# Graph network and expert kernel: three weight loads moved from ScalarE's queue to SyncE's, and VectorE's first steps in another order

## Chip, core and metric

The kernel runs on one core of a Trainium2 chip. The metric is device time in microseconds (us), from one launch to its end; lower is better. The engines are TensorE (PE; PEld is its weight load), VectorE (DVE), ScalarE (ACT), GpSimd (POOL) and SyncE (SP). SP computes nothing: it only issues transfers. A row whose engine ends in q (SPq, ACTq) is that engine's sequencer issuing a DMA.

## The reference, cut to what matters

Eight batches of 1024 tokens with 128 features are normalised and go through a graph network of five layers that shares one gated recurrent cell. Then a mixture of two of eight experts follows, which the change does not touch.

```python
A = (adj != 0).astype(x.dtype)                      # 8 x 1024 x 1024
h = layernorm(x)
for l in range(5):
    m = jnp.einsum('bnd,de->bne', h, weight[l])
    agg = jnp.einsum('bij,bid->bjd', A, m)
    gi, gh = agg @ w_ih.T + b_ih, h @ w_hh.T + b_hh
    r = sigmoid(i_r + h_r); z = sigmoid(i_z + h_z)
    n = tanh(i_n + r * h_n)
    h = (1.0 - z) * n + z * h
x = x + h * mask
```

## The kernel before

The eight batches are worked in four pairs; the two batches of a pair are called lanes, and each lane has two halves of 512 tokens. The state is kept features by tokens (`hT`), and also tokens by features for the aggregation. Every operand of a large product is split into a rounded part and a rest (`nat_hi` and `nat_lo`, `agg_hi` and `agg_lo`, `w_cur` with both): ACT rounds, DVE subtracts, PE multiplies. The layer's weight and the input side of the cell are multiplied into one matrix ahead of time (`combine(n)`, from `w_T` and `w_ihT`), so aggregation comes first: `agg = A h`, then the gates.

Order is written out by hand on each engine, and semaphores tie the engines together. What matters here is the piece ahead of the loops:

- SP loads the first batch's tokens in two halves (`x_half_loaded`), then the adjacency of the first two batches in 16 units of 512 KB (`first_loaded[u]`). Units 0 and 1 go to `a_raw`, units 2 to 5 to `a_next`, 6 and 7 to `xbuf`, 8 to `z_nat`, 9 to `hT`. The second batch's tokens (`xn[1]`) are loaded ahead of unit 4. Units from 10 on reuse a place and first wait until DVE has compared the unit that lay there.
- ACT loads the weights of the input side (`w_ih_nat`), of the five layers (`w_nat`) and of the state's side (`w_hh_nat`), then the mask and the two biases. The biases are loaded one value per descriptor.
- DVE computes the tokens' statistics. POOL makes the inverse deviation of each half (`inverse_deviation`). DVE normalises (`first_norm(h)`), forms the rest of the rounded tokens (`tokens_lo(lane, h)`, behind ACT's `new_x_tokens`) and turns each adjacency unit into zeros and ones (`compare_own(u)`).
- PE first turns `w_ih_nat`, then `w_nat`, then the first half of the tokens (`x_to_features(0, 0)`). It then multiplies unit 0, combines layer 0, multiplies unit 1, turns the second half and `w_hh_nat`, and goes on with units 2 and 3. `aggregate_units` waits for `nat_ready` (from `tokens_lo`) and for the compared unit.

PE's order here:

```python
pe.wait_ge(w_ih_loaded, 16)    # three transposes of w_ih_nat
pe.wait_ge(w_nat_loaded, 16)   # five transposes of w_nat
pe.wait_ge(x_normed, 1)
x_to_features(0, 0)
aggregate_units(0, 0, 1, range(0, 1))
```

Of the kernel before, what the change touches and what calls it, by code (L numbers as in the profile page):

```python
# [13 lines left out]
P = 128  # L14
# [10 lines left out]
def exact(ap):  # L25

    return ap.bitcast(F32)


def build_gnn_ffn(nc, x, adj, nodemask, gnn_w, w_ih, w_hh, b_ih, b_hh, Wr, br, W1, b1, W2, b2, gamma, beta, out):  # L30
    B, N, D = x.shape
    LAYERS = gnn_w.shape[0]
    E, _, F = W1.shape
    KB = N // P
    HW = N // 2
# [17 lines left out]
    def batch(t, b):  # L53

        return t.rearrange("b (k p) d -> b p k d", p=P)[b]
# [3 lines left out]
    with ExitStack() as whole:  # L59
# [27 lines left out]
        def detach(eng):  # L87


            eng.sem_inc(waits_passed, 1)  # L90
# [37 lines left out]
        with ExitStack() as phase1:  # L128
# [28 lines left out]
            w_ih_nat, w_hh_nat = w_gru_nat[:, 0], w_gru_nat[:, 1]  # L157
            w_nat, w_T = sb("w_nat", [P, LAYERS, D]), sb("w_T", [P, LAYERS, D])
# [9 lines left out]
            def first_tile(u):  # L168

                return first_a[u if u < FIRST else 2 + (u - FIRST)]  # L170

            def first_parts(u):

                return u // KB, u // (KB // 2) % 2, u % (KB // 2)
# [4 lines left out]
            w_ih_loaded, w_hh_loaded, w_nat_loaded = sem("w_ih_loaded"), sem("w_hh_loaded"), sem("w_nat_loaded")  # L179
# [34 lines left out]
            def wait_unit(eng, u):  # L214

                by_dve, by_pool = units_before(u)
                if u in POOL_UNITS:
                    eng.wait_ge(pool_compared, by_pool)
                else:
                    eng.wait_ge(a_compared, by_dve)  # L220

            with ExitStack() as stage1:
# [23 lines left out]
                def half(h):  # L246
                    return slice(h * HW, (h + 1) * HW)

                def hblocks(h):
                    return slice(h * HK, (h + 1) * HK)  # L250
# [8 lines left out]
                @block.sync  # L259
                def _(sp):  # L260
                    def chunk(p, l, q):

                        c = CHUNKS * (p + 1) + SLOTS * (l - 1) + q
                        sp.wait_ge(a_compared, c - 1)
                        sp.dma_start(a_raw[:, q % 2], adj_rows[bass.ds(c * P, P), :]).then_inc(a_raw_loaded[q % 2], 16)

                    def weights(lane, layer, slots_done):
                        sp.wait_ge(z_mm, slots_done)
                        sp.dma_start(exact(w_cur[lane][:]), wc_dram[layer]).then_inc(w_cur_loaded[lane], 16)

                    def pair(p, last):
                        if not last:
                            for lane in range(2):
                                sp.wait_ge(hT_ready[lane], 2 * LAYERS * p + 2)
                                detach(sp)
                                sp.wait_ge(nat_ready, S_PAIR * p + 2 + 2 * lane)
                                sp.dma_start(xn[lane][:], batch(x, 2 * p + 2 + lane)).then_inc(xn_loaded[lane], 16)
                        weights(0, 1, S_PAIR * p + 2)
                        with sp.Fori(1, LAST) as l:
                            if not last:  # L280
                                chunk(p, l, 0)
                                chunk(p, l, 1)
                            weights(1, l, S_PAIR * p + SLOTS * l)
                            if not last:
                                chunk(p, l, 2)
                                chunk(p, l, 3)
                            weights(0, l + 1, S_PAIR * p + SLOTS * l + 2)
                        if not last:
                            chunk(p, LAST, 0)
                            chunk(p, LAST, 1)  # L290
                        weights(1, LAST, S_PAIR * p + SLOTS * LAST)
                        if not last:
                            chunk(p, LAST, 2)
                            chunk(p, LAST, 3)
                            weights(0, 0, S_PAIR * p + SLOTS * LAST + 2)
                            weights(1, 0, S_PAIR * (p + 1))

                    for h in range(2):
                        sp.dma_start(xn[0][:, hblocks(h), :], batch(x, 0)[:, hblocks(h), :]).then_inc(x_half_loaded[h], 16)
                    for u in range(FIRST_UNITS):  # L300
                        lane, h, j = first_parts(u)
                        if u >= FIRST:
                            wait_unit(sp, 2 + (u - FIRST))
                        if u == HK:
                            sp.dma_start(xn[1][:], batch(x, 1)).then_inc(x_second_loaded, 16)
                        sp.dma_start(first_tile(u).rearrange("p (k n) -> p k n", n=HW),
                                     adj[lane, 2 * j * P:(2 * j + 2) * P, half(h)].rearrange("(k p) n -> p k n", p=P)).then_inc(first_loaded[u], 16)
                    for dst, src in ((Wr_sb[:], Wr), (br_row[:], br.rearrange("(o e) -> o e", o=1)), (b1_sb[:], b1), (b2_sb[:], b2),
                                     (gb_row[:, 0, :], gamma.rearrange("(o d) -> o d", o=1)),
                                     (gb_row[:, 1, :], beta.rearrange("(o d) -> o d", o=1))):  # L310
                        sp.dma_start(dst, src).then_inc(params_loaded, 16)
                    sp.wait_ge(wc0_split, 1)
                    sp.dma_start(wc_dram[0], exact(w_cur[0][:])).then_inc(wc_stored, 16)
                    for n in range(1, LAYERS):
                        sp.wait_ge(wc_split, n)
                        sp.dma_start(wc_dram[n], wc_stage[n][:, :]).then_inc(wc_stored, 16)
                    sp.wait_ge(wc_stored, 16 * LAYERS)
                    with sp.Fori(0, PAIRS - 1) as p:
                        pair(p, False)
                    pair(PAIRS - 1, True)  # L320
                    for lane in range(2):
                        sp.wait_ge(x1_done, 4 * (PAIRS - 1) + 2 * lane + 2)
                        sp.dma_start(batch(x1_dram, B - 2 + lane), xbuf[lane][:]).then_inc(x_last_stored, 16)
                    sp.wait_ge(x_last_stored, 32)
# [288 lines left out]
                def _(act):  # L613
# [99 lines left out]

                    act.wait_ge(consts_ready, 4)
                    nc.scalar.activation(warm[:], ones[0:1, 0:1], ACT.Sigmoid)
                    act.dma_start(w_ih_nat, w_ih.rearrange("(g p) d -> p g d", p=P)).then_inc(w_ih_loaded, 16)
                    act.dma_start(w_nat[:], gnn_w.rearrange("l d e -> d l e")).then_inc(w_nat_loaded, 16)
                    act.dma_start(w_hh_nat, w_hh.rearrange("(g p) d -> p g d", p=P)).then_inc(w_hh_loaded, 16)
                    act.dma_start(mask_nat[:], nodemask.rearrange("b (k p) -> (b k) p", p=P)).then_inc(mask_loaded, 16)
                    with nc.allow_non_contiguous_dma(reason="384 bias values, one per partition"):  # L720
                        act.dma_start(bias_ih[:], b_ih.rearrange("(g p) -> p g", p=P)).then_inc(bias_loaded, 16)
# [55 lines left out]
                def _(dve):  # L777
                    def new_x_tokens(lane, h):
                        nc.vector.tensor_tensor(nat_lo[lane][:, hblocks(h), :], xn[lane][:, hblocks(h), :],
                                                exact(nat_hi[lane][:, hblocks(h), :]), ALU.subtract).then_inc(nat_ready, 1)  # L780
# [110 lines left out]
                    def first_norm(h):  # L891
                        for k in range(h * HK, (h + 1) * HK):
                            ins = nc.vector.tensor_scalar(xn[0][:, k, :], xn[0][:, k, :], mv1[0][:, k, 0:1], x_half_rstd[:, k:k + 1],
                                                          ALU.subtract, ALU.mult)
                        ins.then_inc(x_normed, 1)

                    def tokens_lo(lane, h):
                        dve.wait_ge(nat_hi_done, 2 * lane + h + 1)
                        new_x_tokens(lane, h)
# [6 lines left out]
                    def compare_own(*units):  # L906
                        for u in units:
                            if u not in POOL_UNITS:
                                compare_unit(dve, u, a_compared)
# [31 lines left out]
                    token_stats(dve, HK, xn[0][:, hblocks(1), :], stat6[:, hblocks(1), :], mv1[0][:, hblocks(1), :], stats_step, 1, stats_done)  # L941
                    dve.wait_ge(first_rstd, 2)
                    first_norm(0)
                    compare_own(0)
                    tokens_lo(0, 0)
                    dve.wait_ge(norm_step, 2)
                    first_norm(1)
                    dve.sem_inc(ln1_done[0], 1)
                    compare_own(1)
                    first_features_lo(0)  # L950
                    tokens_lo(0, 1)
                    compare_own(2)
                    dve.wait_ge(wc0_hi_done, 1)
                    nc.vector.tensor_tensor(w_cur[0][:, G:2 * G], ps_wc[0][:, 0:G], exact(w_cur[0][:, 0:G]), ALU.subtract).then_inc(wc0_split, 1)
# [592 lines left out]
```

## Time and profile before

| what | value |
|---|---|
| median of 3 runs | 863.22 us (862.91 to 864.37) |
| the profiled execution's own time | 863.95 us |
| its span, first to last instruction | 862.3 us |
| PE busy over the span | 798.5 us, 93% |
| DVE busy over the span | 659.9 us, 77% |
| first instruction of PE | 7.62 us |

The span is 1.65 us shorter than the profiled execution's time; the rest lies around it. A busy share is an average over stages. The first 26 us of the span are the stage that the change touches, and its waits are to be read from the rows of that stretch.

### The profile page before, as it was taken

The page shows a single profiled execution, that of the slowest core. Times are in us where ns is not written, and L with a number is a line of the kernel's source. Part 1 is how long each engine was busy: PE and PEld are TensorE (multiplying, and loading weights), DVE is VectorE, ACT ScalarE, POOL GpSimd, SP SyncE. Part 2 cuts the span into 40 slices and gives each one's busy share as a digit, 9 for nine tenths or more (in the row PEclk, how much of TensorE's full clock was granted, in tenths as well). Part 3 has the DMA queues.
Part 4 walks back from the last instruction along what each step waited for, and adds up shares of the span by engine and source line. Part 5 has one row for each costly group of instructions (what it writes and reads, how often), then busy time and mean ns, then how long its engine had stood idle before and what let it go on. Part 6 is the DMA issues. An engine that isn't in the chain of part 4 may idle for free. (4 is left out here: it accounts for less than half of the span.)

```text
span 862.3 us, 12679 instructions
## 1 busy us (share of the span) xinstructions
PE 798.5 (93%) x3711; PEld 651.0 (75%) x3711; DVE 659.9 (77%) x1388; ACT 461.0 (53%) x729; POOL 291.4 (34%) x298
## 2 busy tenths in 40 slices
PE   4989999999999999999999999999999978887783
PEld 3778888887788888887888888888888867665662
DVE  4978767778976776888777778866666666899897
ACT  2634444486344445863444468544444328988872
POOL 1546000006870000089500002830000043788886
PEclk9999999999999999999999999999999967999997
DMA  9662223222612223225222231221001028464433
GB/s 296 250 186 86 70 89 108 69 92 68 207 67 91 98 78 116 61 91 164 91 88 88 91 109 43 91 68 37 18 18 36 1 73 236 140 182 139 122 89 95
DMA packets 75440, 89.30 MB, mean 104 GB/s; under 512 B 4420, under 2 KB 57110, under 8 KB 75414
## 3 DMA queue, kind: packets, MB, share of 16 engines
q1 hardware_dynamic: 70198, 77.76, 28.4%
q0 software_dynamic: 2880, 10.49, 4.0%
q10 hardware_dynamic: 2336, 0.76, 0.4%
q8 instruction: 11, 0.18, 0.1%
q14 instruction: 15, 0.12, 0.0%
HBM read 74.44 MB, written 14.55 MB: 103 GB/s over the span
## 5 line engine op out<-in xcount | busy, mean ns | idle before, releaser
L423 PE MATMUL ps_agg<-a_mat,nat_hi 128*128 128x512 f32 x608 | 237.8, 391 | 0.0
L423 PE MATMUL ps_agg<-a_mat,nat_lo 128*128 128x512 f32 x608 | 236.7, 389 | 0.0
L423 PEld LDWEIGHTS ps_agg<-a_mat,nat_hi 128*128 128x128 f32 x608 | 114.2, 188 | 23.6
L423 PEld LDWEIGHTS ps_agg<-a_mat,nat_lo 128*128 128x128 f32 x608 | 114.2, 188 | 23.5
L829 DVE SCALAR_TENSOR_TENSOR cand<-ps_hn,bias_hh,cand 128x512 f32<-128x512 f32 x78 | 58.5, 750 | 73.4 <-ACT cand L634 72.9
L665 ACT ACTIVATE hT_hi<-hT 128x512 fp32r<-128x512 f32 x62 | 39.2, 632 | 140.0 <-DVE hT L871 140.0
L333 POOL DMA_DIRECT2D x_dram<-xbuf x6 | 5.6, 940 | 315.0 <-DVE xbuf L795 315.0
L650 ACT ACTIVATE cand<-cand,bias_ih 128x512 f32<-128x512 f32 x78 | 56.6, 725 | 91.4 <-DVE cand L832 91.4
L634 ACT ACTIVATE cand<-ps_r,bias_rz 128x512 f32<-128x512 f32 x78 | 53.7, 688 | 81.0 <-PE ps_r L441 80.1
L879 DVE TENSOR_TENSOR hT_lo<-hT,hT_hi 128x512 fp32r<-128x512 f32 x62 | 45.3, 731 | 43.4 <-ACT hT_hi L665 43.4
L441 PE MATMUL ps_in<-agg_hi,w_cur 128*128 128x512 f32 x160 | 69.5, 434 | 0.0
L441 PE MATMUL ps_r<-hT_hi,w_hhT 128*128 128x512 f32 x160 | 62.5, 391 | 2.9 <-DVE agg_lo L913 2.9
L821 DVE TENSOR_TENSOR agg_lo<-ps_agg,agg_hi 128x512 fp32r<-128x512 f32 x77 | 52.8, 686 | 14.9 <-ACT agg_hi L632 14.3
L441 PE MATMUL ps_z<-hT_hi,w_hhT 128*128 128x512 f32 x160 | 63.1, 394 | 0.0
L441 PE MATMUL ps_z<-agg_hi,w_cur 128*128 128x512 f32 x160 | 62.8, 393 | 0.0
L441 PE MATMUL ps_r<-agg_hi,w_cur 128*128 128x512 f32 x160 | 62.6, 391 | 0.0
L441 PE MATMUL ps_hn<-hT_hi,w_hhT 128*128 128x512 f32 x160 | 62.3, 389 | 0.0
L869 DVE TENSOR_TENSOR gate_z<-gate_z,diff 128x512 f32<-128x512 f32 x78 | 54.7, 701 | 8.2
L832 DVE TENSOR_TENSOR cand<-ps_in,cand 128x512 f32<-128x512 f32 x78 | 54.0, 692 | 8.4 <-PE ps_in L441 0.5
L871 DVE TENSOR_TENSOR hT<-cand,gate_z 128x512 f32<-128x512 f32 x78 | 55.2, 708 | 2.7
L866 DVE TENSOR_TENSOR diff<-hT,cand 128x512 f32<-128x512 f32 x78 | 53.8, 690 | 2.9 <-ACT cand L650 2.9
L411 PE MATMUL ps_t<-ident,hT 128*128 128x128 f32 x320 | 48.5, 274 | 7.6 <-DVE hT L871 6.4
(235 smaller groups left out, 1815.4 us busy)
## 6 DMA issues: line engine op xcount, KB each, us to landing
a_raw<-in_adj_dram SPq DMA_DIRECT2D x50, 512.0 KB, 3.4
w_cur<-wc_dram SPq DMA_DIRECT2D x38, 384.0 KB, 3.7
a_next<-in_adj_dram SPq DMA_DIRECT2D x8, 512.0 KB, 9.4
xbuf<-in_x_dram POOLq DMA_DIRECT2D x8, 512.0 KB, 4.6
z_in<-z_dram SPq DMA_DIRECT2D x8, 512.0 KB, 4.3
w_raw<-in_L_ffn_W_dram SPq DMA_DIRECT2D x32, 128.0 KB, 2.3
z_res<-z_dram SPq DMA_DIRECT2D x8, 512.0 KB, 4.6
x_res<-x_dram SPq DMA_DIRECT2D x8, 512.0 KB, 5.8
```

The lines of the kernel that those rows point to most:

```text
L411: tr = nc.tensor.transpose(ps_t[h][:, k * P:(k + 1) * P], hT[lane][:, h * HW + k * P:h * HW + (k + 1) * P], ident[:])
L423: mm = nc.tensor.matmul(ps_agg[h][:], part[lane][:, k, :], a_mat[lane][:, k, half(h)], start=(k == 0 and part is nat_hi), stop=(k == KB - ...
L441: mm = nc.tensor.matmul(ps[:], a, b, start=(n == 0), stop=(n == len(terms) - 1))
L634: nc.scalar.activation(cand[h][:], ps_r[:], ACT.Sigmoid, bias=bias_rz[:, 0:1]).then_inc(r_act, 1)
L650: nc.scalar.activation(cand[h][:], cand[h][:], ACT.Tanh, bias=bias_ih[:, 2:3]).then_inc(n_act, 1)
L821: nc.vector.tensor_tensor(agg_lo[1 - h][:], ps_agg[1 - h][:], exact(agg_hi[1 - h][:]), ALU.subtract).then_inc(agg_split, 1)
L829: nc.vector.scalar_tensor_tensor(cand[h][:], ps_hn[:], bias_hh[:, 2:3], cand[h][:], ALU.add, ALU.mult).then_inc(cand_done, 1)
L832: nc.vector.tensor_tensor(cand[h][:], ps_in[:], cand[h][:], ALU.add).then_inc(pre_done, 1)
L866: nc.vector.tensor_tensor(diff[:], hT[lane][:, half(h)], cand[h][:], ALU.subtract).then_inc(diff_done, 1)
L869: nc.vector.tensor_tensor(gate_z[h][:], gate_z[h][:], diff[:], ALU.mult).then_inc(zd_done, 1)
L871: nc.vector.tensor_tensor(hT[lane][:, half(h)], cand[h][:], gate_z[h][:], ALU.add).then_inc(h_done, 1)
L879: nc.vector.tensor_tensor(hT_lo[lane][:, half(h)], hT[lane][:, half(h)], exact(hT_hi[lane][:, half(h)]), ALU.subtract).then_inc(hT_ready[l ...
```

## The change

The loads of `w_ih_nat` and `w_nat` leave ACT's queue and stand on SP's, behind the tokens of the first batch and ahead of the adjacency. The load of `w_hh_nat` stands on SP's queue ahead of unit 2. Mask and biases stay with ACT. On DVE both token halves are normalised before the first comparison, and both `tokens_lo` stand ahead of a comparison where they stood behind one.

```diff
@@ SP
                     for h in range(2):
                         sp.dma_start(xn[0][:, hblocks(h), :], batch(x, 0)[:, hblocks(h), :]).then_inc(x_half_loaded[h], 16)
+                    sp.dma_start(w_ih_nat, w_ih.rearrange("(g p) d -> p g d", p=P)).then_inc(w_ih_loaded, 16)
+                    sp.dma_start(w_nat[:], gnn_w.rearrange("l d e -> d l e")).then_inc(w_nat_loaded, 16)
                     for u in range(FIRST_UNITS):
                         lane, h, j = first_parts(u)
+                        if u == 2:
+                            sp.dma_start(w_hh_nat, w_hh.rearrange("(g p) d -> p g d", p=P)).then_inc(w_hh_loaded, 16)
@@ ACT
                     nc.scalar.activation(warm[:], ones[0:1, 0:1], ACT.Sigmoid)
-                    act.dma_start(w_ih_nat, w_ih.rearrange("(g p) d -> p g d", p=P)).then_inc(w_ih_loaded, 16)
-                    act.dma_start(w_nat[:], gnn_w.rearrange("l d e -> d l e")).then_inc(w_nat_loaded, 16)
-                    act.dma_start(w_hh_nat, w_hh.rearrange("(g p) d -> p g d", p=P)).then_inc(w_hh_loaded, 16)
@@ DVE
                     first_norm(0)
-                    compare_own(0)
-                    tokens_lo(0, 0)
                     dve.wait_ge(norm_step, 2)
                     first_norm(1)
                     dve.sem_inc(ln1_done[0], 1)
+                    tokens_lo(0, 0)
+                    compare_own(0)
+                    tokens_lo(0, 1)
                     compare_own(1)
                     first_features_lo(0)
-                    tokens_lo(0, 1)
                     compare_own(2)
```

On SP, the transfers from the first tokens on, before the change (`w_gru_nat` holds both `w_ih_nat` and `w_hh_nat`; `xn` of 128x4x128 is a half of the first batch's tokens, of 128x8x128 the second batch's):

```order
L299 DMA xn<-in_x_dram 128x4x128 x2
L306 DMA a_raw<-in_adj_dram 128x2x512 x2
L306 DMA a_next<-in_adj_dram 128x2x512 x2
L305 DMA xn<-in_x_dram 128x8x128
L306 DMA a_next<-in_adj_dram 128x2x512 x2
```

The same place of the changed kernel:

```order
L299 DMA xn<-in_x_dram 128x4x128 x2
L300 DMA w_gru_nat<-in_L_gnn_w_ih_dram 128x3x128
L301 DMA w_nat<-in_L_gnn_weight_dram 128x5x128
L310 DMA a_raw<-in_adj_dram 128x2x512 x2
L305 DMA w_gru_nat<-in_L_gnn_w_hh_dram 128x3x128
L310 DMA a_next<-in_adj_dram 128x2x512 x2
L309 DMA xn<-in_x_dram 128x8x128
```

Two transfers now stand ahead of units 0 and 1, and a third ahead of unit 2.

On DVE, from the statistics of the second token half on, before the change (`a_mat` is a comparison's result, `nat_lo` that of `tokens_lo`, `hT_lo` that of `first_features_lo`):

```order
L97 BN_STATS stat<-xn 128x6 x4
L102 BN_AGGR mv_0<-stat 128x2 x4
L893 TENSOR_SCALAR xn<-xn,mv_0,x_half_rstd 128x128 x4
L207 TENSOR_SCALAR a_mat<-a_raw 128x2x512
L779 TENSOR_TENSOR nat_lo<-xn,nat_hi 128x512
L893 TENSOR_SCALAR xn<-xn,mv_0,x_half_rstd 128x128 x4
L207 TENSOR_SCALAR a_mat<-a_raw 128x2x512
L903 TENSOR_TENSOR hT_lo<-ps_t,hT_hi 128x512
L779 TENSOR_TENSOR nat_lo<-xn,nat_hi 128x512
L207 TENSOR_SCALAR a_mat<-a_next 128x2x512
```

The same place of the changed kernel:

```order
L97 BN_STATS stat<-xn 128x6 x4
L102 BN_AGGR mv_0<-stat 128x2 x4
L894 TENSOR_SCALAR xn<-xn,mv_0,x_half_rstd 128x128 x8
L780 TENSOR_TENSOR nat_lo<-xn,nat_hi 128x512
L207 TENSOR_SCALAR a_mat<-a_raw 128x2x512
L780 TENSOR_TENSOR nat_lo<-xn,nat_hi 128x512
L207 TENSOR_SCALAR a_mat<-a_raw 128x2x512
L904 TENSOR_TENSOR hT_lo<-ps_t,hT_hi 128x512
L207 TENSOR_SCALAR a_mat<-a_next 128x2x512
```

The instructions are the same ones. The second normalisation has moved ahead of comparison 0, and each `nat_lo` ahead of a comparison that it stood behind.

## Rows read from the trace of the kernel before

**Rows 1.** Instructions in order of time, PE: start, duration, engine, line, what, idle before

```profile
7.62 0.87 PE L536 MATMUL ps_in<-ident,w_gru_nat 128*128 128x128 f32 x3 [7.62 <-DMA w_gru_nat<-in_L_gnn_w_ih_dram]
...
12.84 1.12 PE L540 MATMUL ps_r<-ident,w_nat 128*128 128x128 f32 x4 [4.35 <-DMA w_nat<-in_L_gnn_weight_dram]
...
14.68 0.78 PE L528 MATMUL ps_agg<-a_mat,nat_hi 128*128 128x512 f32 x1
15.25 0.63 PE L528 MATMUL ps_agg<-a_mat,nat_lo 128*128 128x512 f32 x1
15.68 0.63 PE L528 MATMUL ps_agg<-a_mat,nat_hi 128*128 128x512 f32 x1
...
18.18 0.40 PE L528 MATMUL ps_agg<-a_mat,nat_lo 128*128 128x512 f32 x1
18.41 0.40 PE L528 MATMUL ps_agg<-a_mat,nat_hi 128*128 128x512 f32 x1
...
19.31 0.49 PE L552 MATMUL ps_z<-ident,w_gru_nat 128*128 128x128 f32 x3
```

**Rows 2.** PE in three stretches: us, busy (instructions), granted clock, DMA share, GB/s

```profile
25.55:48.00 22.45, 21.98 (x99) 1.00 0.51 182
48.00:260.00 212.00, 207.64 (x968) 1.00 0.33 107
...
716.00:720.00 4.00, 4.00 (x13) 0.50 0.90 259
```

**Rows 3.** Instructions in order of time, DVE

```profile
4.05 0.87 DVE L97 BATCH_NORM_STATS2 stat<-xn 128x6 f32<-128x128 f32 x4 [4.05 <-DMA xn<-in_x_dram]
...
7.04 1.11 DVE L893 TENSOR_SCALAR xn<-xn,mv,x_half_rstd 128x128 f32<-128x128 f32 x4 [0.30 <-POOL x_half_rstd L112]
9.98 0.69 DVE L207 TENSOR_SCALAR a_mat<-a_raw 128x1024 fp32r<-128x1024 f32 x1 [1.83 <-DMA a_raw<-in_adj_dram]
10.59 0.69 DVE L779 TENSOR_TENSOR nat_lo<-xn,nat_hi 128x512 fp32r<-128x512 f32 x1
...
22.42 1.64 DVE L97 BATCH_NORM_STATS2 stat<-xn 128x6 f32<-128x128 f32 x8
```

**Rows 4.** Instructions in order of time, ACT

```profile
8.53 0.49 ACT L724 ACTIVATE w_ihT<-ps_in 128x384 f32<-128x384 f32 x1 [6.08 <-PE ps_in L536]
...
15.55 0.62 ACT L615 ACTIVATE nat_hi<-xn 128x512 fp32r<-128x512 f32 x1
```

**Rows 5.** Instructions in order of time, POOL

```profile
7.30 1.04 POOL L112 TENSOR_TENSOR x_half_rstd<-x_half_rstd,neg_half 128x4 f32<-128x4 f32 x1
```

**Rows 6.** Second batch's tokens: SP's issue of the load, and issue to landing

```profile
4.09 2.00 SPq L305 DMA_DIRECT2D xn<-in_x_dram  x1
...
xn<-in_x_dram SPq DMA_DIRECT2D x1, 512.0 KB, 13.7
```

**Rows 7.** DMA queues from 0 to 3.3 us (q1 SP, q10 ACT): packets, MB, share

```profile
q1 hardware_dynamic: 493, 0.25, 27.1%
```

**Rows 8.** DMA queues from 3 to 3.5 us

```profile
q1 hardware_dynamic: 348, 0.17, 114.8%
```

**Rows 9.** DMA queues from 0 to 7.3 us

```profile
q1 hardware_dynamic: 1283, 0.97, 45.9%
q10 hardware_dynamic: 668, 0.33, 16.7%
```

**Rows 10.** DMA queues from 8 to 8.5 us

```profile
q1 hardware_dynamic: 75, 0.15, 77.2%
q10 hardware_dynamic: 78, 0.04, 26.4%
```

**Rows 11.** DMA queues from 12.5 to 13.5 us

```profile
q1 hardware_dynamic: 369, 0.27, 89.8%
q10 hardware_dynamic: 349, 0.03, 30.6%
```

**Rows 12.** DMA queues from 17 to 22 us

```profile
q1 hardware_dynamic: 1004, 1.93, 105.0%
```

## The prediction, made blind

> **What bounds the kernel now.** I read the table of stretches first, for PE. From 25.55 to 48 us PE is busy 21.98 of 22.45 us, and from 48 to 260 us 207.64 of 212 [rows 2]. So once it runs, PE is the bound and the rest of the kernel hangs on when it gets going. Time taken out ahead of its steady run should come off the end one for one. Next I read PE in order of time. It turns `w_ih_nat` at 7.62, then stands idle 4.35 us until `w_nat` lands at 12.84, and multiplies unit 0 from 14.68 [rows 1]. What else unit 0 needs is there earlier: the comparison of unit 0 starts at 9.98, when its transfer lands, and `nat_lo` follows at 10.59 [rows 3], so both are done by 11.3. The wait that ends last in the opening is the one for `w_nat`. It lies 1.84 us ahead of unit 0 (14.68 - 12.84).
>
> Why it lands late is in the DMA queues. From 8 to 8.5 us SP's queue moved 75 packets and ACT's 78, yet SP's carried 0.15 MB and ACT's 0.04 [rows 10]. The two queues take turns by packet. An adjacency packet is 2 KB and one of a weight 512 B, so the weights got about a fifth of the bytes.
>
> **The three loads.** `w_ih_nat` is 384 packets of 512 B, `w_nat` 640, `w_hh_nat` 384; a token half is 512. In the new order 1024 token packets and 1024 weight packets stand ahead of unit 0 on one queue. ACT's queue now begins with the mask (64 packets) and the biases (768 of a few bytes each), which take turns with them: 832 more.
>
> Rates: small packets alone went at 348 in half a microsecond [rows 8]; with biases in the mix 369 + 349 = 718 in one microsecond [rows 11]. So a bias packet costs the same turn as one of 512 B, and I take 700 per us. Adjacency packets went at 1004 / 5 = 201 per us [rows 12], so a unit of 256 takes 1.3 us. By 3.3 us 493 were moved [rows 7], some 284 by 3.0.
>
> Lower bound of unit 0's landing: (2048 + 832 - 284) / 700 = 3.7, so 6.7; plus 1.3, so 8.0. From the last packet to the landing it takes 0.7 at best: the first token half's 512 packets are through at about 3.33 and DVE starts at 4.05 [rows 3, 7]. That gives 8.7.
> Upper bound: by 7.3 us SP had moved 1283 packets, which is the tokens and unit 0, and ACT 668 [rows 9]; unit 0 landed at 9.98, 2.7 later. In the place of those 668 there are now 1024 + 832 = 1856, so 1188 more, or 1.7 us: it lands at 11.7. With half of the biases behind it (384 / 700 = 0.55) it is 11.1. I take 11.0, close to the upper bound, because that one contains whatever slows the start of this very transfer: by the rates alone its last packet was due at 3.0 + (1951 - 256 - 284) / 700 + 1.3 = 6.3, not 7.3.
>
> `w_nat` goes through at 6.7, or at 7.7 with that one microsecond. With 0.7 to 2.7 of landing it is there between 7.4 and 10.4; I take 9.1. PE could then begin unit 0 at 9.1 + 1.84 = 10.9 (bounds 9.2 and 12.3).
>
> The Trainium skill's page "DMA: Bandwidth & Descriptors", section "Issuing engines are not separate DMA queues", says that transfers issued by different engines run on the same 16 DMA engines and that issuing from another one saves only the sequencer's issue time. By that rule alone the move would be worth about nothing. The trace agrees on the shared engines: the two queues' shares are 77.2 and 26.4% together [rows 10]. What the rule leaves open is order, and that is what moves here.
>
> **DVE's new order.** Same instructions, no cost by themselves. The second half's inverse deviation is done at 7.30 + 1.04 = 8.34 [rows 5], the second normalisation (1.11 [rows 3]) by 9.5, `nat_lo` starts then and holds DVE 0.61 (9.98 to 10.59 [rows 3]), and comparison 0 can start at 10.1 and end at 10.8. That is the floor of unit 0's start. It is hidden here by the wait for the transfer: comparison 0 starts at 11.0 and ends at 11.7. Without that cover the normalisation would cost 1.1. In the old order with `w_nat` early, `nat_lo` would end 0.6 behind the comparison; this is what the reorder itself gives.
> Comparison 1 now stands behind the second `nat_lo`, which waits for ACT's `nat_hi`, at 15.55 or 2.71 behind `w_nat` before [rows 1, 4]. It ends at `w_nat` + 2.71 + 0.62 + 0.61 + 0.69 = `w_nat` + 4.6. PE wants unit 1 3.1 behind the start of unit 0 (one product of 0.43 ahead of 18.18), so never ahead of `w_nat` + 1.84 + 3.1 = + 4.9. Hidden, by 0.3 at the least.
>
> **What comes after.** Unit 1 lands at 11.0 + 1.3 = 12.3, wanted at about 14. `w_hh_nat` lands 0.55 later, 12.9, wanted at 19.31 - 3.0 = 16.3 [rows 1]; unit 2 at 14.2, wanted at 16.8. The second batch's tokens landed at 4.09 + 13.7 = 17.8 [rows 6]; the bytes ahead of them are the same set, and they are wanted at 22.42 - 3.0 = 19.4 [rows 3]. SP issues three DMAs more, some 0.5 each, under a backlog of packets. ACT issues three fewer, ahead of a wait for PE that ended at 8.53 [rows 4]; nothing is gained there.
>
> **PE's rate.** Products of 512 columns followed one another at 0.43 us at 15.25 and 15.68, and at 0.23 at 18.18 and 18.41 [rows 1]. These are the two levels, 1.2 and 2.4 GHz, though the profile's clock column reads 1.00 from the start. The full rate was there 3.5 us behind the start of unit 0. If that holds again, the shift costs nothing. If the full rate comes only at 18.18 as before, the 1.13 us of work up to the transposes of `w_hh_nat` doubles and the next 0.7 us run at half: a loss of 1.1 + 0.35, say 1.5. PE also works earlier now, on `w_nat`. I take 0.4.
>
> **Sum.** Unit 0 starts at 11.7 in the place of 14.68: -3.0. Rate: +0.4. Together -2.6. The profiled execution took 863.95, so 861.35; it lies 0.73 above the median of 863.22, which becomes 860.6. Its own bounds: start at 10.8 and no loss, -3.9; start at 12.3 and 1.4 lost, -1.0.
>
> **Rivals.**
> - *PE stays at half rate.* The idle time between the new transposes and unit 0 (some 10.9 to 11.7) may delay the full rate to the old instant. For: only one continuous start is in the trace. Against: the gap is short beside the 4.35 of before. Gain 3.0 - 1.5: 861.7.
> - *The move doesn't do what it says.* The weights land with the bytes, whichever queue carries them, and unit 0 pays for what `w_nat` gains. Against: the packet counts [rows 9, 10]. Unit 0 would land at 14.0: 863.2.
> - *The opening flows freely.* No slow start, the DVE chain is the floor: start at 10.8, -3.9, 859.3.
> - *Slower: SP's queue is held.* The issue of the second tokens took 2.00 us where others take 0.5 [rows 6]. With 2048 packets issued ahead of unit 0, that hold could come three times (unit 0, `w_hh_nat`, `xn[1]`), and the tokens would land at 17.8 + 6 = 23.8 where 19.4 is wanted. DVE's statistics stand ahead of `agg_lo` and the comparisons of units 4 to 6, and PE waits for these. It decides from 22.0 on (19.4 + 2.6); at 23.8 it is 1.8 slower, 865.0. Against: the engines have a full backlog while SP is held.
>
> **Chances.** Forecast, gains of 1.8 to 3.6: 0.60. Half rate: 0.20. No effect: 0.05. Free flow: 0.10. Held queue: 0.05. No change means within 0.2% (1.7 us), about what a measurement of this kernel can tell. Faster: 0.60 + 0.10 = 0.70; same: 0.20 + 0.05 = 0.25; slower 0.05. Another stretch at half rate lies at 716 to 720 us with PE fully busy [rows 2], and the three runs span 1.46 us; I add a little for that. Range 859.0 to 862.4: it leaves out the no-effect and slower cases and the tails.
>
> **What would show it.** `w_nat` landing at 8 to 10 where it was 12.84; comparison 0 waiting for its transfer until about 11; unit 0 at 11.7; 0.23 us between products by about 15.5; the steady run of PE 2.6 earlier than 25.55 and a span shorter by the same. It is wrong if unit 0 starts beyond 13, if products still go at 0.43 us past 17, or if the shift is there at 48 us and gone at the end.

## The result, and the profile after

The changed kernel took 859.41 us in the median of 6 runs (859.06 to 861.08), the kernel before 863.14 (862.63 to 864.37, 6 runs). The ratio is 0.996, with a 95% interval of 0.9948 to 0.9972: some 3.7 us faster. The forecast was 860.6, 2.6 faster, with a range of 859.0 to 862.4.

The profiled execution took 859.19 us, its span is 857.5. PE in order of time in the changed kernel, to be held against [rows 1]:

```profile
6.47 0.87 PE L540 MATMUL ps_in<-ident,w_gru_nat 128*128 128x128 f32 x3 [6.47 <-DMA w_gru_nat<-in_L_gnn_w_ih_dram]
8.34 1.11 PE L544 MATMUL ps_r<-ident,w_nat 128*128 128x128 f32 x4 [0.99 <-DMA w_nat<-in_L_gnn_weight_dram]
...
10.64 0.76 PE L532 MATMUL ps_agg<-a_mat,nat_hi 128*128 128x512 f32 x1
11.20 0.63 PE L532 MATMUL ps_agg<-a_mat,nat_lo 128*128 128x512 f32 x1
11.63 0.63 PE L532 MATMUL ps_agg<-a_mat,nat_hi 128*128 128x512 f32 x1
...
14.12 0.39 PE L532 MATMUL ps_agg<-a_mat,nat_lo 128*128 128x512 f32 x1
14.35 0.39 PE L532 MATMUL ps_agg<-a_mat,nat_hi 128*128 128x512 f32 x1
...
15.24 0.49 PE L556 MATMUL ps_z<-ident,w_gru_nat 128*128 128x128 f32 x3
...
21.47 0.50 PE L445 MATMUL ps_r<-hT_hi,w_hhT 128*128 128x512 f32 x1 [1.06 <-DVE agg_lo L914]
```

`w_nat` is there at 8.34 in the place of 12.84, and PE waits 0.99 us for it instead of 4.35. Unit 0 starts at 10.64, 4.04 earlier. The first gates (`ps_r`) start at 21.47, where they started at 25.55 before: 4.08 earlier.

DVE and POOL at the same place, against [rows 3, 5]:

```profile
3.85 0.87 DVE L97 BATCH_NORM_STATS2 stat<-xn 128x6 f32<-128x128 f32 x4 [3.85 <-DMA xn<-in_x_dram]
...
8.17 1.12 DVE L894 TENSOR_SCALAR xn<-xn,mv,x_half_rstd 128x128 f32<-128x128 f32 x4 [0.23 <-POOL x_half_rstd L112]
9.20 0.68 DVE L780 TENSOR_TENSOR nat_lo<-xn,nat_hi 128x512 fp32r<-128x512 f32 x1
9.80 0.69 DVE L207 TENSOR_SCALAR a_mat<-a_raw 128x1024 fp32r<-128x1024 f32 x1
11.70 0.69 DVE L780 TENSOR_TENSOR nat_lo<-xn,nat_hi 128x512 fp32r<-128x512 f32 x1 [1.21 <-ACT nat_hi L619]
12.31 0.68 DVE L207 TENSOR_SCALAR a_mat<-a_raw 128x1024 fp32r<-128x1024 f32 x1
...
18.35 1.64 DVE L97 BATCH_NORM_STATS2 stat<-xn 128x6 f32<-128x128 f32 x8
```

Comparison 0 starts at 9.80 with no idle time ahead of it. Before, DVE stood idle 1.83 us for this transfer. So the transfer no longer ends last; the chain of two normalisations and `nat_lo` does. Unit 0 had been issued at 3.16 and took 6.4 to land (the minimum below, of units 0 and 1), so it was there at about 9.56:

```profile
3.16 1.04 SPq L310 DMA_DIRECT2D a_raw<-in_adj_dram  x2
...
DMA to landing us min/median/max: 6.4/6.9/7.3
```

The two queues between 4 and 6 us of the changed kernel (q1 SP, q10 ACT; packets, MB, share of 16 engines):

```profile
q1 hardware_dynamic: 781, 0.39, 70.7%
q10 hardware_dynamic: 490, 0.01, 15.1%
```

ACT's 490 packets, nearly all of the biases, took 15.1% of 32 engine-us, 10 ns each; SP's of 512 B took 29 ns. They do not cost the same turn.

PE in the later stretches, to be held against [rows 2]:

```profile
21.47:48.00 26.53, 25.10 (x113) 1.00 0.70 251
25.55:48.00 22.45, 21.02 (x97) 1.00 0.64 227
48.00:260.00 212.00, 209.29 (x976) 1.00 0.31 102
...
716.00:720.00 4.00, 4.00 (x18) 0.85 0.96 269
```

PE is about as full as before, and the gain of the opening is still there at the end: the two spans differ by 862.3 - 857.5 = 4.8. That is 0.7 more than the 4.08 of the opening, and the 0.7 lies ahead of 260 us. From the first gates to there PE stood idle 1.43 + 2.71 = 4.14 us in the changed kernel, and 0.47 + 4.36 = 4.83 before [rows 2]. The first kernel's profiled execution lay 0.81 above its median of the six runs, this one 0.22 below, so the medians' 3.7 is the better number.

### The profile page after: what moved, and what is told of

Read it like the earlier page. It is cut to its first block and busy times, and to the rows that moved or that the text cites. A ratio compares the mean times of both kernels' runs of the same rounds, so it can differ in the third digit from the quotient of the medians.

```text
span 857.5 us, 12679 instructions
## 1 busy us (share of the span) xinstructions
PE 798.3 (93%) x3711; PEld 650.7 (76%) x3711; DVE 659.3 (77%) x1388; ACT 461.0 (54%) x729; POOL 290.8 (34%) x298
```

## The experiments

In each, "before" is the kernel before the change, run beside it on the same chip. On the chip of the first four experiments the runs spread more than in the first comparison (before: 860.4 to 867.3, 35 runs), so I give the ratio to before with its interval, and read the mechanism in the trace. The start of unit 0 and of the first gates serve as measures of the opening. The last column is what is left of the traced execution's span behind the first gates. All times in the table's last three columns are of one traced execution each.

| run | ratio to before (95%) | unit 0 | first gates | rest of the span |
|---|---|---|---|---|
| before | 1 | 14.68 | 25.55 | 836.7 |
| changed | 0.9960 (0.9948 to 0.9972) | 10.64 | 21.47 | 836.1 |
| loads only | 0.9972 (0.9957 to 0.9987) | 11.53 | 23.31 | 836.9 |
| order only | 1.0006 (0.9991 to 1.0021) | 15.37 | 25.96 | 835.6 |
| units held | 0.9968 (0.9951 to 0.9986) | 12.10 | 23.96 | 835.0 |
| late biases | 0.9966 (0.9946 to 0.9985) | 10.87 | 21.53 | 835.7 |
| changed, second time | 0.9960 (0.9944 to 0.9975) | 10.48 | 21.21 | 839.3 |
| busy PE | 0.9949 (0.9935 to 0.9962) | 10.66 | 19.89 | 836.4 |
| busy PE, old order | 0.9995 (0.9983 to 1.0007) | 14.21 | 23.45 | 835.4 |
| all | 0.9970 (0.9956 to 0.9984) | 10.69 | 21.53 | 839.0 |
| busy gaps | 0.9937 (0.9923 to 0.9951) | 10.77 | 20.00 | 836.3 |
| busy PE, second time | 0.9952 (0.9935 to 0.9968) | 10.73 | 21.45 | 837.5 |
| changed, third time | 0.9963 (0.9950 to 0.9977) | 10.95 | 22.79 | 836.4 |

The rest of the span moves between 835.0 and 839.3 from trace to trace, and not with the opening. So the time of one traced execution says little of an edit.

**The loads alone.**

```diff
 first_norm(0)
+compare_own(0)
+tokens_lo(0, 0)
 dve.wait_ge(norm_step, 2)
 first_norm(1)
 dve.sem_inc(ln1_done[0], 1)
-tokens_lo(0, 0)
-compare_own(0)
-tokens_lo(0, 1)
 compare_own(1)
 first_features_lo(0)
+tokens_lo(0, 1)
 compare_own(2)
```

> The three loads on SyncE's queue as in the changed kernel, VectorE's order as before the change. In the changed kernel unit 0 landed at 9.56 us (issued 3.16, 6.4 to landing) and w_nat at 8.34. Theory (the bytes ahead of w_nat were the bound, the order of VectorE gives a little): comparison 0 waits until 9.56 and the rest of the rounded tokens starts 0.61 later and ends at 10.9, so PE starts unit 0 at 11.0 in the place of 10.64: some 0.35 slower than the changed kernel, 859.8. Rival (VectorE's order carries half or more of the gain, because comparison 0 held up the second normalisation): 861.3 or more.

Median 862.4 against 864.89, 2.5 faster than before. PE and DVE of this run:

```profile
11.53 0.79 PE L532 MATMUL ps_agg<-a_mat,nat_hi 128*128 128x512 f32 x1 [0.51 <-DVE nat_lo L780]
...
16.39 0.85 PE L407 MATMUL ps_t<-ident,xn 128*128 128x128 f32 x4
```

```profile
10.18 0.69 DVE L207 TENSOR_SCALAR a_mat<-a_raw 128x1024 fp32r<-128x1024 f32 x1 [2.05 <-DMA a_raw<-in_adj_dram]
10.79 0.68 DVE L780 TENSOR_TENSOR nat_lo<-xn,nat_hi 128x512 fp32r<-128x512 f32 x1
```

PE waits 0.51 us for `nat_lo`, which here stands behind comparison 0. That is the price of the old order, as the prediction had it (0.6). The other 0.38 of the 0.89 by which unit 0 is later than in the changed kernel is a later landing in this execution: comparison 0 starts at 10.18 against 9.80. The first gates are 1.84 later, not 0.89: products still went at 0.43 us until 16.39. The loads alone carry most of the gain. The order's part rests on the 0.51 of this one trace. By the medians the gain is 1.2 less than the changed kernel's 3.7, where 0.35 was expected, but the two ran on different chips and their intervals overlap from 0.9957 to 0.9972.

**The order alone.** The same lines in the other sense, on the kernel before.

> VectorE's new order alone, the three loads on ScalarE's queue as before the change. Theory (w_nat's landing decides): w_nat lands at 12.8 and unit 0 starts at 14.7 as before; comparison 1 now ends 4.6 behind w_nat's landing where PE wants unit 1 at 4.4 behind it, so 0 to 0.2 slower than the kernel before: 863.2. Rival (the order carries the gain): 861.3 or less.

Median 865.4 against 864.89, and the interval includes 1. `w_nat` landed at 13.54 in this execution and unit 0 followed at 15.37:

```profile
13.54 1.11 PE L540 MATMUL ps_r<-ident,w_nat 128*128 128x128 f32 x4 [4.09 <-DMA w_nat<-in_L_gnn_weight_dram]
...
15.37 0.78 PE L528 MATMUL ps_agg<-a_mat,nat_hi 128*128 128x512 f32 x1
```

With `w_nat` late, no gain of DVE's order can be seen.

**Units held behind the weights, which stay on ACT's queue.** Shown against the changed kernel.

```diff
-sp.dma_start(w_ih_nat, ...)
-sp.dma_start(w_nat[:], ...)
+sp.wait_ge(w_nat_loaded, 16)
 for u in range(FIRST_UNITS):
     lane, h, j = first_parts(u)
-    if u == 2:
-        sp.dma_start(w_hh_nat, ...)
@@ ACT
+act.dma_start(w_ih_nat, ...)
+act.dma_start(w_nat[:], ...)
+act.dma_start(w_hh_nat, ...)
 act.dma_start(mask_nat[:], ...)
```

> The three loads stay on ScalarE's queue as before the change, but SyncE holds unit 0 and all behind it until w_nat has landed; VectorE's order is the new one. Theory (what matters is that no adjacency packets take turns with the weights, not which queue carries them): w_nat lands at 8 to 9 on ScalarE's queue too, unit 0 some 3.1 behind its issue, at about 11.6, and PE starts it at about 12.3: 1.7 slower than the changed kernel, 861.1, still 2 faster than before. Rival (ScalarE's queue itself is late): w_nat lands at 11 or later, unit 0 starts beyond 14.7, and the time is 863.1 or more.

Median 861.68, 3.2 faster than before. PE:

```profile
7.15 1.11 PE L541 MATMUL ps_r<-ident,w_nat 128*128 128x128 f32 x4 [0.58 <-DMA w_nat<-in_L_gnn_weight_dram]
...
12.10 0.76 PE L529 MATMUL ps_agg<-a_mat,nat_hi 128*128 128x512 f32 x1 [2.71 <-DVE a_mat L207]
```

On ACT's queue, with no adjacency beside it, `w_nat` landed at 7.1: earlier than on SP's queue in the changed kernel. So ACT's queue is not late in itself; what counts here is which bytes are ahead or beside. This agrees with the rule of the Trainium skill, page "DMA: Bandwidth & Descriptors", section "Issuing engines are not separate DMA queues", that transfers of all issuing engines interleave on the same DMA engines. Unit 0 started at 12.10, near the 12.3 expected. The median's 3.2 is more than the 1.6 by which the first gates of this trace came earlier than before (25.55 - 23.96); behind them this trace is the shortest of all (835.0).

**Biases behind unit 3.**

```diff
+                        if u == HK:
+                            sp.dma_start(bias_ih[:], ...)
+                            sp.dma_start(bias_hh[:], ...)
                             sp.dma_start(xn[1][:], batch(x, 1))...
@@ ACT
-                        act.dma_start(bias_ih[:], ...)
-                        act.dma_start(bias_hh[:], ...)
```

> The changed kernel, with the two bias loads (768 packets of a few bytes) on SyncE's queue behind unit 3 in the place of ScalarE's. Theory (each bias packet costs a turn, but the landings were no longer the bound of unit 0's start, VectorE's chain was): w_nat and unit 0 land some 0.9 to 1.1 us earlier, at 7.3 and 8.5, VectorE still starts comparison 0 at 9.8 behind its two normalisations, unit 0 starts at 10.6 and the time is the changed kernel's, 859.4. Rival (landings still bound the start): 858.5 or less.

Median 861.41, 3.5 faster than before, as the changed kernel is. `w_nat` was there at 7.28, 1.06 earlier than in the changed kernel's first trace and 0.57 earlier than in its second (7.85); 0.9 to 1.1 was expected. Unit 0 did not come earlier: DVE waited for it until 10.03 against the 8.5 that I had expected.

```profile
7.28 1.12 PE L547 MATMUL ps_r<-ident,w_nat 128*128 128x128 f32 x4 [0.21 <-DMA w_nat<-in_L_gnn_weight_dram]
...
10.03 0.69 DVE L207 TENSOR_SCALAR a_mat<-a_raw 128x1024 fp32r<-128x1024 f32 x1 [0.26 <-DMA a_raw<-in_adj_dram]
```

So the bias packets don't hold unit 0 up. Part of what does are its own first packets. With units held and nothing else in the queues, from 9 to 10 us and then from 11 to 12 us SP's queue moved:

```profile
q1 hardware_dynamic: 128, 0.26, 98.4%
...
q1 hardware_dynamic: 204, 0.39, 103.0%
```

The adjacency's first packets of 2 KB took 16 / 128 = 0.123 us of an engine each (at 98.4%), the later ones 0.081. That is the "slow start" of the prediction, and it moves with the adjacency. It is worth some 0.3 us by these two rows (128 packets over 16 engines, 0.042 us each). Why unit 0 landed no earlier without the biases stays open beyond that.

**PE kept busy.** 18 transposes of the identity, into `ps_z`, which is written anew later. No result depends on them.

```diff
 pe.wait_ge(ident_ready, 1)
+for n in range(18):
+    nc.tensor.transpose(ps_z[:, 0:D], ident[:], ident[:])
 pe.wait_ge(w_ih_loaded, 16)
```

> The changed kernel itself once more, beside the other kernels of this call, since this chip's runs of before spread more widely (860.4 to 867.3). Theory (the start of unit 0 sets the gain): 0.9957 of the time before within its interval, unit 0 near 10.6. Rival (the first result was that chip's alone): no difference.

> The changed kernel with 18 transposes of the identity on PE ahead of its wait for w_ih (into a PSUM tile that is overwritten later), so PE works from 1.9 to about 6 us. Theory (products ran at half rate until 3.5 to 5 us behind unit 0, and that costs on the way to unit 1): products of unit 0 follow at 0.23 us, unit 1 then waits for comparison 1 until 13.0 and ends at 14.0 in the place of 14.9, so the first gates start 0.8 earlier than in the changed kernel and the time is 0.8 shorter; where the changed kernel's execution had the late full rate (as with the loads alone), up to 1.8. Rival (the rate isn't on the path): the same time.

Medians side by side: before 864.42, changed 861.5, busy PE 860.07 (5 runs each of the latter two). The intervals of the last two overlap (table), so their difference of 1.4 alone proves nothing. In the profiled execution products went at the full rate from unit 0 on:

```profile
10.66 0.47 PE L532 MATMUL ps_agg<-a_mat,nat_hi 128*128 128x512 f32 x1 [1.74 <-DVE a_mat L207]
10.96 0.39 PE L532 MATMUL ps_agg<-a_mat,nat_lo 128*128 128x512 f32 x1
11.20 0.40 PE L532 MATMUL ps_agg<-a_mat,nat_hi 128*128 128x512 f32 x1
...
19.89 0.50 PE L445 MATMUL ps_r<-hT_hi,w_hhT 128*128 128x512 f32 x1 [1.04 <-DVE agg_lo L916]
```

Unit 0 starts where it did, and the first gates are 1.58 earlier than in the changed kernel. I had expected 0.8, with unit 1 held by comparison 1 until 13.0; comparison 1 ended at 11.7 here.

**The kernel before with PE kept busy**, with 30 more ahead of the wait for `w_nat`.

> The kernel before the change, with 18 such transposes ahead of the wait for w_ih and 30 between the transposes of w_ih and the wait for w_nat. Theory: the transposes of w_nat and of the tokens, unit 0, the product of layer 0 and unit 1 run at the full rate, 0.5 + 0.85 + 0.64 earlier, up to 2.0 faster than before (861.1 where before is 863.1), with w_nat still landing at 12.8. Rival (the rate isn't on the path, or falls back in the wait for w_nat): no difference.

Inconclusive. The profiled execution had its first gates at 23.45, 2.1 earlier, as expected, and its span is 858.9. But the median is 864.5 against 864.42: three of 12 runs lie at 860.5 to 862.3, the others at 863.4 to 865.8.

```profile
7.98 0.55 PE L538 MATMUL ps_in<-ident,w_gru_nat 128*128 128x128 f32 x3 [2.00 <-DMA w_gru_nat<-in_L_gnn_w_ih_dram]
8.36 5.11 PE L541 MATMUL ps_z<-ident 128*128 128x128 f32 x30
```

The 30 transposes took 5.11 us here; the granted clock was 0.50 from 9.2 to 12.5. In an execution where PE runs at half rate throughout they take longer than the wait for `w_nat` lasts, and push unit 0 back. That would make two groups; the other executions have no trace, so it is argued and not shown.

**All together**, with late biases, `tokens_lo(0, 0)` and `compare_own(0)` ahead of the second normalisation and `compare_own(1)` ahead of `tokens_lo(0, 1)`.

> A version meant to beat both: the changed kernel with PE busy from 1.9 us, the bias loads behind unit 3 on SyncE's queue, and on VectorE the rest of the first half's tokens and comparison 0 ahead of the second normalisation, comparison 1 ahead of the second half's rest. Theory: comparison 0 starts when unit 0 lands, at 9.6 to 10.0, unit 0 starts at 10.4 at the full rate and unit 1 no longer waits for comparison 1, so it ends near 13.1: the first gates at 19.7 in the place of 21.5, 1.8 shorter than the changed kernel. Rival (another wait takes its place, the second half's tokens or unit 2's landing at 13.4): 0.8 or less.

Median 862.25: no better than the changed kernel (861.5), where 1.8 less was expected. Its slower runs are those with a lower granted clock: 863.4 to 863.8 us at 0.973 to 0.974, 859.0 to 859.6 at 0.976 to 0.979. In the traced execution the rate fell back in the middle of unit 0, behind 2.07 us of idle time. The starts below are 0.31, 0.23 and 0.33 us apart, and the next follows at 0.43:

```profile
10.69 0.47 PE L535 MATMUL ps_agg<-a_mat,nat_hi 128*128 128x512 f32 x1 [2.07 <-DVE a_mat L207]
11.00 0.39 PE L535 MATMUL ps_agg<-a_mat,nat_lo 128*128 128x512 f32 x1
11.23 0.54 PE L535 MATMUL ps_agg<-a_mat,nat_hi 128*128 128x512 f32 x1
11.56 0.63 PE L535 MATMUL ps_agg<-a_mat,nat_lo 128*128 128x512 f32 x1
...
21.53 0.50 PE L448 MATMUL ps_r<-hT_hi,w_hhT 128*128 128x512 f32 x1 [1.05 <-DVE agg_lo L916]
```

The granted clock shows the same fall (us, PE busy, granted clock, DMA share, GB/s):

```profile
8.00:11.30 3.30, 1.23 (x9) 1.00 1.05 372
11.40:14.70 3.30, 3.30 (x8) 0.50 1.16 306
```

In the busy PE run before it, 1.74 us of idle time stood ahead of unit 0 and the rate held. The earlier `w_nat` made the idle time ahead of unit 0 longer, and unit 0 itself started no earlier, since its transfer lands at 9.8 whatever DVE's order is.

**Gaps filled.**

```diff
 tr.then_inc(turned_on_pe, 1)
+for n in range(3):
+    nc.tensor.transpose(ps_z[:, 0:D], ident[:], ident[:])
 pe.wait_ge(w_nat_loaded, 16)
 ...
 x_to_features(0, 0)
+for n in range(6):
+    nc.tensor.transpose(ps_z[:, 0:D], ident[:], ident[:])
 aggregate_units(0, 0, 1, range(0, 1))
```

> The changed kernel with 18 transposes of the identity ahead of PE's wait for w_ih, 3 more ahead of its wait for w_nat and 6 more ahead of unit 0. In the run with 18 alone and late biases, PE fell back to half rate in the 2.07 us of idle time ahead of unit 0. Theory: with the gaps filled the full rate holds in most executions, unit 1 ends near 13.2 to 14.0, the first gates start at 19.9 to 20.3 where the changed kernel's start at 21.5, and the median is 1.0 to 1.5 below the changed kernel's of this call. Rival (the extra transposes run at half rate and push unit 0 back, or the gaps didn't matter): no gain over the kernel with 18 alone.

> The kernel with 18 transposes ahead of the wait for w_ih once more, to see whether it is below the changed kernel on another set of runs: 0.8 to 1.5 below its median of this call by the theory, within 0.3 by the rival.

> The changed kernel, as the measure of the two kernels beside it: 0.996 of the kernel before, within its interval.

Medians side by side: before 863.51, changed 860.82, 18 transposes 859.68, gaps filled 857.99 (857.43 to 859.22, 6 runs each of the latter three). The last beats both kernels: 5.5 below before, 2.8 below the changed one, where 1.0 to 1.5 was expected. Its slowest run is below the changed kernel's fastest (859.63), though the two ratios' intervals still just touch (0.9951 and 0.9950). In the traces its first gates are 22.79 - 20.00 = 2.79 earlier, about the whole difference. The 18 transposes alone are 1.1 below the changed kernel, within the 0.8 to 1.5 expected, but their interval overlaps with its. PE with the gaps filled:

```profile
10.77 0.47 PE L532 MATMUL ps_agg<-a_mat,nat_hi 128*128 128x512 f32 x1 [0.65 <-DVE a_mat L207]
11.07 0.39 PE L532 MATMUL ps_agg<-a_mat,nat_lo 128*128 128x512 f32 x1
...
13.34 0.60 PE L407 MATMUL ps_t<-ident,xn 128*128 128x128 f32 x4
```

The same place in the changed kernel run beside it:

```profile
10.95 0.77 PE L532 MATMUL ps_agg<-a_mat,nat_hi 128*128 128x512 f32 x1 [0.92 <-DVE a_mat L207]
11.51 0.63 PE L532 MATMUL ps_agg<-a_mat,nat_lo 128*128 128x512 f32 x1
...
15.78 0.95 PE L407 MATMUL ps_t<-ident,xn 128*128 128x128 f32 x4
```

The transposes of the second half, which end this piece, are 2.57 us behind the start of unit 0 in the one and 4.83 in the other; in the first trace of the changed kernel it was 4.17 (14.81 against 10.64). With 18 transposes alone the first traced execution ran unit 0 at the full rate (first gates at 19.89), the second at half rate (21.45). So 18 alone bring the full rate early in some executions only. PE's idle time right ahead of unit 0 was 0.65 us in that second execution too, as with the gaps filled, so the short gap does not bring the full rate by itself; with the gaps filled the transposes of `w_nat` already went at the full rate (0.66 us from 8.26 on, against 1.11 in the second execution with 18 alone), ahead of the last six. One trace of each can't tell which of the nine extra transposes counted.

## Why the prediction held, point by point

- **PE's wait for `w_nat` ends last, and the gain passes to the end.** Shown: 4.04 at unit 0, 4.08 at the first gates, and the order alone, with `w_nat` late, gives nothing.
- **The weights are slow because their small packets take turns with the adjacency's.** The held units show that the adjacency beside them is what delays them: 7.15 on the same queue of ACT, against 12.84 before and 13.54 with the order alone. That the delay comes by turns is read from the packet counts [rows 10].
- **`w_nat` at 9.1 (7.4 to 10.4).** It was 8.34.
- **Unit 0 lands at 11.0 (8.7 to 11.7).** This is the step that failed, in size: it was 9.56, earlier than before (9.98), and comparison 0 did not wait for it. I took a value near the upper bound, which adds 1188 packets at a full turn each, 1.7 us, to the landing before and leaves all behind it as it was. The packets of 2 KB started by 7.62 us before and by 8.34 us in the changed kernel are 256, one unit, in both (2061 - 1805 and 3254 - 2998; the first line is of before, from 0 to 7.62 us, the second of the changed kernel, from 0 to 8.34):

```profile
DMA packets 2061, 1.42 MB, mean 186 GB/s; under 512 B 61, under 2 KB 1805, under 8 KB 2061
```

```profile
DMA packets 3254, 1.61 MB, mean 193 GB/s; under 512 B 886, under 2 KB 2998, under 8 KB 3254
```

So the packets cost 0.7 us and not 1.7, and the time from the last packet to the landing shrank from 2.4 us to 1.2, where the bound had held it fixed. The prices of the packets account for most of the first part: a bias packet took 10 ns of an engine where I had charged 23 (1 / 700 of a us over 16 engines), 0.6 us too much for the 768 of them. Why the second part shrank stays open. The prediction's reading that SP's 1283 packets by 7.3 us were the tokens and unit 0 was also off: these are 1.05 MB, and 0.97 MB had moved [rows 9].

- **The floor of DVE's chain, comparison 0 from 10.1 and unit 0 at 10.8.** It was 9.80 and 10.64, and it decided, where the forecast had it hidden under the transfer. So of the cases laid out, the opening came nearest to the one called free flow (0.10; 859.3 forecast, 859.41 measured), not to the likeliest, whose gains of 1.8 to 3.6 lie below both the 4.08 of the opening and the 3.7 of the medians. The time fell inside the range because the range reached down to that rival, not because the sum was right. Nor was that rival right in full: it had no slow start, and the first adjacency packets are slow.
- **DVE's new order is worth 0.6 once `w_nat` is early.** 0.51 of PE's wait in the one trace with the loads alone.
- **Comparison 1, `w_hh_nat`, unit 2 and the second tokens stay covered.** They did: in the trace after, units 1 and 2 start at 13.19 and 15.87 right behind the work ahead of them, with no wait, and the second tokens' statistics start at 18.35, right behind `mask_tok` as before.
- **PE's rate costs 0.4.** In the profiled execution nothing: the full rate came 3.48 us behind the start of unit 0, as before. But it was not settled by the change. In the third run of the changed kernel products still went at 0.43 us past 15.35, and the first gates were 1.3 later. From unit 0 to the first gates it took 11.8 us there, as with the loads alone and the units held, against 10.8 in the first trace and 10.9 before: so the late rate costs 1.0 where the rival had 1.5. That rival is real in some executions; how many of the untraced runs are of which kind is not known.
- **The other rivals.** The move did what it says, as `w_nat` and unit 0 both came earlier. SP's queue was not held: the load of the second tokens was issued at 6.28 in 1.10 us, and landed 9.9 later, at 16.2, earlier than before.

The opening of the profiled execution gained 4.08 where the sum had 2.6. The difference of 1.5 is its two terms: 1.06 at unit 0 (11.7 against 10.64) and 0.4 of rate that was not lost. The medians gained 3.7, 1.1 more than forecast.

## What to carry to other kernels

Order first by who waits: small-packet loads that a first matrix product needs belong ahead of large ones in the same queue, or the large ones must be held; which engine issued them was of no weight here. When a late operand is made early, look for the next chain of small steps behind it (here two normalisations and a subtraction), and set the forecast by the later of both, not by the transfer's worst case. Where PE idles ahead of its first products, cheap work in the gaps can be worth as much as an earlier transfer: 2.8 us here, beside the 2.7 of the change on the same chip. It must be short enough not to push the real work back, which is argued from the run on the old order and not shown.

## What the runs showed of the hardware that I had not expected

- The first adjacency packets took 0.123 us each of a DMA engine, later ones 0.081, also when the other queue was nearly empty. Packets of a few bytes took 10 ns beside packets of 512 B at 29.
- The profile's clock column reads 1.00 throughout the opening, while products of 512 columns follow at 0.43 us at first and at 0.23 later, the levels of 1.2 and 2.4 GHz. The two do not contradict each other: the trace's first clock record is the rise to the full rate, at 14.03 us in the changed kernel, 18.10 before and 16.49 in the third trace of the changed kernel, and the column counts what lies ahead of the first record as 1.00. The products change their spacing at the same moments (14.12 and 18.18), and where the rate fell later, the column has it (0.50 from 11.4 to 14.7 us with all together). So ahead of the first rise, the spacing of the products tells the rate and the column does not. The Trainium skill's page "TensorE: Matmul & The Clock Gate", section "Part 1: The HAM clock gate (the "warmup" mystery)", warns that on trn2 the clock's trace events have been observed to be unreliable; in these traces the events and the spacing agree.
- The same section says that the throttled state is the default and that activity releases it. These traces agree: all 13 begin at half rate and rise while PE works. In the changed kernel the full rate came 3.48 us behind the start of unit 0 (14.12 - 10.64) in the first trace, and not before 4.83 behind it (15.78 - 10.95) in the third. With the same 18 transposes ahead the clock rose at 6.06 us in one execution and at 13.87 in the other. What decides between them stays open.
- The full rate can be lost again after PE has stood idle. The granted clock fell to 0.50 with all together (2.07 us of idle time ahead of unit 0) and in the old order with PE busy (2.00 us ahead of 7.98). It also fell in the second trace of the changed kernel, in the middle of the run: PE stood idle 1.98 us ahead of 401.86, and the granted clock is 0.50 from 402.8 to 406.1. At the same place of the first trace the idle time was 1.37 us and the clock stayed at 1.00, and in the busy PE run it stayed up over 1.74 us.
- The runs of one and the same kernel spread by 3 to 8 us on two of the other chips (before 6.9, late biases 8.3 on one of them), against about 2 in the first comparison and 1.5 in the changed kernel's third. The late full rate in the opening explains about 1 us of it, a fall in the middle of the run as above some more; the rest was not looked into.
